# A transformer block with two-expert routing on eight cores: four moves in the order of work

**Profile.** One profiled execution on the slowest core, in us unless ns is written; L12 is line 12 of the kernel. 1 busy time (PEld: TensorE's weight loads), 2 busy tenths in 40 slices (PEclk: granted clock), 3 DMA queues, 4 the chain that ended last, 5 costly groups with the idle time before them and its releaser, 6 DMA issues.

```text
span 1117.5 us, 25367 instructions; the slowest of 8 cores (1105.2 to 1117.5 us)
## 1 busy us (share of the span) xinstructions
PE 1032.8 (92%) x9717; PEld 664.4 (59%) x9793; DVE 601.1 (54%) x897; ACT 516.9 (46%) x1117; POOL 357.8 (32%) x373
## 2 busy tenths in 40 slices
PE   1899898999999999999999999999889599999998
PEld 0355566676777777776776776767654244444443
DVE  2640755576555556436555655553137576767521
ACT  1464554555656556646656566555253103213130
POOL 3340343414421442244244243343211405224010
PEclk9999899999999999999999999999999799999999
DMA  9989638837830785288487478888893644342311
GB/s 206 253 217 168 118 61 138 153 80 150 169 75 24 144 153 103 68 156 156 95 148 146 98 151 149 152 141 149 179 195 124 143 128 137 95 139 68 107 54 67
DMA packets 56104, 146.93 MB, mean 131 GB/s; under 512 B 23271, under 2 KB 23665, under 8 KB 46250
## 3 DMA queue, kind: packets, MB, share of 16 engines
q0 software_dynamic: 36672, 102.62, 49.8%
q1 hardware_dynamic: 19314, 42.69, 11.5%
HBM read 740.05 MB, written 22.81 MB: 683 GB/s over the span
## 4 chain that ended last, share of the span: by engine, by line
PE 83%; DMA 7%; issue 4%; DVE 3%; ACT 2%; POOL 1%; DVEq 0%; POOLq 0%; SPq 0%; ACTq 0%
PE PF L929 25%; PE PF L953 21%; PE PF L1026 10%; PE PF L980 7%; PE PF L702 5%; DMA W<-e1w,CIX 3%; DMA XST<-x 2%; PE PF L688 2%; PE PB L785 2%; PE PF L894 2%; PE PF L811 1%; PE PF L823 1%; DMA W<-f2w 1%; PE PB L832 1%; PE PF L1029 1%
## 5 line engine op out<-in xcount | busy, mean ns | idle before, releaser
L929 PE MATMUL PF<-XGT,W 128*128 128x128 bf16 x4992 | 310.0, 221 | 16.6 <-DMA W<-e1w,CIX 8.9
L929 PEld LDWEIGHTS PF<-XGT,W 128*128 128x128 bf16 x4992 | 292.5, 99 | 27.6 <-issue 20.2
L953 PE MATMUL PF<-W,EHT 128*128 128x512 bf16 x1210 | 280.2, 379 | 4.0 <-ACT EHT L1561 2.1
L1561 ACT ACTIVATE EHT<-PF,BIASP 128x128 bf16<-128x128 f32 x624 | 174.9, 373 | 215.3 <-PE PF L929 215.0
L953 PEld LDWEIGHTS PF<-W,EHT 128*128 128x128 bf16 x1248 | 115.4, 98 | 126.3 <-issue 1.8
L1026 PE MATMUL PF<-W,MID 128*128 128x512 bf16 x498 | 116.5, 384 | 13.7 <-DMA W<-f2w 11.7
L980 PE MATMUL PF<-HT,W 128*128 128x512 bf16 (+1 forms) x519 | 112.4, 372 | 3.5 <-ACT MID L1632 1.6
L566 POOL DMA_INDIRECT W<-e1w,CIX x64 | 79.9, 1249 | 102.1 <-PE PF L929 88.0
L1632 ACT ACTIVATE MID<-PF,CF 128x512 bf16<-128x512 f32 x64 | 43.9, 687 | 128.3 <-PE PF L980 128.3
L1340 DVE TENSOR_REDUCE SMX<-E 120x8 f32<-120x960 bf16 (+1 forms) x36 | 39.6, 1101 | 113.1 <-ACT E L1570 81.9
L566 POOL DMA_INDIRECT W<-e2w,CIX x64 | 65.2, 1018 | 108.1 <-PE PF L953 91.4
(11 more groups left out here) (214 smaller groups left out, 1221.2 us busy)
## 6 DMA issues: line engine op xcount, KB each, us to landing
yd<-YO SPq DMA_DIRECT2D x39, 256.0 KB
XR<-x SPq DMA_DIRECT2D x16, 512.0 KB, 4.2
out<-XA SPq DMA_DIRECT2D x32, 256.0 KB, 2.7
XST<-x SPq DMA_DIRECT2D x10, 512.0 KB, 9.0
xnd<-XT SPq DMA_DIRECT2D x16, 256.0 KB, 5.3
W<-e1w POOLq DMA_DIRECT2D x4, 1024.0 KB
W<-e2w POOLq DMA_DIRECT2D x4, 1024.0 KB
W<-f1w POOLq DMA_DIRECT2D x4, 1024.0 KB
```

The source lines that it names most:

```text
L929: i = e.matmul(bank(n % 2)[:, 128 * mm: 128 * mm + 128], W1[b][:, 2048 * k + 128 * m: 2048 * k + 128 * m + 128], XGT[p % 2][:, 128 * k: 12 ...
L953: i = e.matmul(bank(2 + h2), EHT[:, 128 * k: 128 * k + 128], W2[b][:, 1024 * k + 512 * h2: 1024 * k + 512 * h2 + 512], start=(k == 0), sto ...
L1561: e.activation(EHT[:, 128 * m: 128 * m + 128], bank(n % 2)[:, 128 * (m % 4): 128 * (m % 4) + 128], AF.Silu, bias=BIASP[:, NP * m + p: NP * ...
```

**Starting point.**

| | before |
|---|---|
| median of three runs | 1119.24 us (1117.44 to 1123.35) |
| the profiled execution | 1119.19 us |
| its span, slowest core (4) | 1117.5 us |
| spans of the cores | 1105.2 to 1117.5 us |
| busy: TensorE / VectorE / ScalarE / GpSimd | 92% / 54% / 46% / 32% of the span |
| the chain that ended last | TensorE 83%, DMA 7%, issue 4%, VectorE 3% |
| DMA in the chain, by line | 3% weights of the experts' first layer, 2% x, 1% weights of the feed-forward's second layer |

**Computes.**

```python
def reference(x, ...):                        # x: 8 x 2048 x 1024
    xn = layernorm(x)
    # attention branch
    xi = rmsnorm(xn @ down_w + down_b) * norm1_w              # 512 wide
    o1 = window_attention(xi[..., :256], window 10, shift 5)
    o2 = window_attention(xi[..., 256:], window 20, shift 10)
    r = xn + concat(o1, o2) @ up_w + up_b
    h = rmsnorm(r) * norm2_w
    a = r + gelu(h @ ffn_w1 + ffn_b1) @ ffn_w2 + ffn_b2       # 1024 -> 2048 -> 1024
    # expert branch, 8 experts, the best 2 of each token
    logits = silu(xn @ rw1 + rb1) @ rw2 + rb2
    w = softmax(top2(logits))
    y = xn + sum_e w[e] * (silu(xn @ ew1[e] + eb1[e]) @ ew2[e] + eb2[e])
    return x + a + y
```

**Patch.** Four things. The last tile of a slab is normalised before the next slab's first tile is summed. At block 36 the up projection's weights are issued behind the check for block 37 instead of ahead of it. The feed-forward's units are issued as none at block 36, then 0 and 1 at the start of block 37 and 2 at its end, then 3 to 5 at block 38 (before: 0 at block 36, 1 at block 37, 2 to 5 at block 38); and units 6 and 7 are issued ahead of the second tile's gathers of expert rows, `rows_of(1)`, and no longer behind them. On VectorE the first three `add_experts` stand one `residual` earlier. No arithmetic changes.

```diff
--- before.py
+++ after.py
@@ -617,7 +617,7 @@
                 e.wait_ge(l2_ps, p)
                 reload(p, 2)
                 if g == 7:
-                    for u in range(1, 2) if p < NP - 1 else range(2, 6):
+                    for u in range(0, 2) if p < NP - 1 else range(3, 6):
                         ahead(8, u)
 
             e.wait_ge(l1_ps, 16 * p + 8)
@@ -625,17 +625,17 @@
                 ahead(g + 1, units[0])
             if p + 2 < NP:
                 gather(p + 2)
+            if p + 1 < NP and GROUP[p + 1] == g:
+                e.wait_ge(l1_ps, 16 * (p + 1))
+                reload(p + 1, 1)
             if p == NG:
 
 
                 e.wait_ge(e_s, NG)
                 e.wait_ge(av_ps, NG - 1)
                 e.dma_start(WUP[:, :], CN["uw"].ap()).then_inc(d_up, 16)
-            if p + 1 < NP and GROUP[p + 1] == g:
-                e.wait_ge(l1_ps, 16 * (p + 1))
-                reload(p + 1, 1)
-            if g == 7 and i == 0:
-                ahead(8, 0)
+            if p == NP - 2:
+                ahead(8, 2)
 
             e.wait_ge(l2h_ps, p + 1)
             for u in units[1:]:
@@ -659,12 +659,12 @@
 
         rows_of(0)
         for c in range(NTC):
+            if c == 0:
+
+                ahead(8, 6)
+                ahead(8, 7)
             if c + 1 < NTC:
                 rows_of(c + 1)
-            if c == 0:
-
-                ahead(8, 6)
-                ahead(8, 7)
             if c + 4 < NTC:
                 rstd2(c + 4)
 
@@ -1080,11 +1080,14 @@
                 e.scalar_tensor_tensor(xi, RB[nt % 2][:, :], col("n1c", m, m + 1), xi, ALU.mult,
                                        ALU.mult).then_inc(xin_s, 1)
 
-        moments(0)
-        for c in range(1, NTC):
+
+
+        for c in range(NTC):
             moments(c)
-            normalise(c - 1)
-        normalise(NTC - 1)
+            if c % 4:
+                normalise(c - 1)
+            if c % 4 == 3:
+                normalise(c)
         e.wait_ge(d_cf, 16)
         scale_xi(0)
 
@@ -1440,13 +1443,13 @@
         add_rows(1)
         residual(4)
         add_rows(2)
+        add_experts(0)
         residual(5)
         add_rows(3)
-        add_experts(0)
+        add_experts(1)
         residual(6)
-        add_experts(1)
+        add_experts(2)
         residual(7)
-        add_experts(2)
         add_experts(3)
         for s in range(NNT):
```

More of the change, by code:

```diff
@@ L661, in _ @@
         for c in range(NTC):
-            if c + 1 < NTC:
-                rows_of(c + 1)
             if c == 0:
@@ L667, in _ @@
                 ahead(8, 7)
+            if c + 1 < NTC:
+                rows_of(c + 1)
             if c + 4 < NTC:
```

**Predicted.** TensorE was taken to bound the kernel, through idle stretches the change touches. Start 11.5 plus end 12 minus middle 1 gives 22.5 us off 1119.2, about 1096.5 us, range 1089 to 1106.

**Effect.** Faster: a run takes 0.83% less time than it did.

The changed kernel took 0.9917 of the time before (95% interval 0.989 to 0.9944): 9 us less, where 22.5 us less had been forecast. The median of the runs that the ratio counts is 1108.3 us.

The account below looks back on a forecast made before the run.

Parts of the forecast that it names:

- The start: From kernel start through the router: tile 3 normalised before tile 4's x arrives, with nothing behind it taking the gain back; 11.5 us less.
- the forecast of 10 to 13: At the start: TensorE's down matmuls move 10 to 13 us forward, as tile 3 is transposed and copied by about 21 us.
- the router waited: In the start's stretch: a router wait for a later tile of x may cost 1 us.
- The middle: Blocks 37 and 38: block 37's check wait goes, block 38 waits instead; nets about nothing, 0 to 2 us worse.
- forecast to wait up to about 4: Block 38, begun at 806.65 us before, waits until 806 to 810, its check behind up weights and units 0 and 1.
- The end: Feed-forward's second layer: units 6 and 7 issued at about 844 us land near 860, layer starts at about 873; 12 us less.
- a later VectorE: At the end: VectorE's later residuals may take 1 to 2 us back from the gain.
- the way to a slower kernel: Earlier 2 MB delay the residuals' rows, block 38's check comes late, router's phase waits: about 1122 us; slower given 0.02.

**Why the forecast of 22.5 us less came out as 9 us.**

The start's new order gave 9.5 us, which is nearly the whole of the measured gain; the earlier weights of the feed-forward's second layer were to give another 12 us and gave about 2 on six of the eight cores, since a load that the up projection needs came late behind them. Added up, 9.5 and 2, less what the middle cost (estimated below at 0 to 4 us), agrees with the 9 measured.

**What bounded the kernel** was read rightly: TensorE was idle for 10 to 15 us near the end for the last weights of the feed-forward, and for 13 us at the start for tile 4 of x, a tile that its work didn't need yet.

**The start, forecast at 11.5 us, gave 9.5.** The first down matmul came 11.4 us earlier (32.6 to 21.2 us, means of the cores), inside the forecast of 10 to 13. The first expert matmul came 9.5 us earlier (150.6 to 141.1): the router waited 0.2 to 1.2 us for a tile of x, as had been foreseen. On cores 0 to 3 about 1.1 us of the rest was lost ahead of the router's last logits and about 0.7 us behind the matmuls with the experts' first biases; what took the latter is open. With this reordering alone the kernel took 0.9913 of the time before (0.9881 to 0.9945), and with the whole change 0.9917. So this is the main cause of the measured gain.

**The middle, forecast at 0 to 2 us worse, is not settled in size.** Moving the up weights behind the check of block 37 took away that block's wait of 2.4 to 4.7 us, and block 38, which had waited 2.7 us or less and was forecast to wait up to about 4, then waited 7.5 to 8.9 us, as its check stands behind the up weights and two units of 1 MB. So the two waits together grew from about 5 to about 8 us. The whole stage doesn't show this clearly: it took 677.0 us before and 675.9 us after (means), but 675.7 us with only the start changed and 677.5 to 681.1 us in four other kernels with the changed middle, so the cost is estimated at 0 to 4 us. With the middle put back into a kernel in which those rows come first, the stage was 3.5 us shorter on cores 0 to 3 and the next stretch 2.4 us longer; the kernel's time showed no clear difference.

**The end, forecast at 12 us, is the step that failed: on six of eight cores it gave only the 2 us behind the second layer's start.** The weights did land in time when issued at 825 us instead of 860 (core 0), and their wait of 9.8 to 15.3 us went on every core. From this gain the forecast took off only 1 to 2 us, for a later VectorE. In its sum it put at nothing what the 2 MB would do to a load of 256 KB, the normalised rows of tile 4 that VectorE's `residual(4)` adds, which SyncE issues within 1 us of the same moment. Issued 0.9 us behind the 2 MB of weights it was in use after 16.4 to 19.8 us, and the up projection of tile 5 on TensorE waited 8.9 to 12.3 us. Issued 0.4 to 0.5 us ahead of them, on two cores of the same run, it was in use after 4.8 to 5.5 us and TensorE didn't wait. The forecast had named this delay, as the way to a slower kernel, and given such an outcome a chance of 0.02.

Two more runs show it. Where GpSimd waited for those rows before it issued the weights, the kernel took 0.9826 of the time before (0.9781 to 0.987), 1097.6 us, which is what had been forecast for the change itself (1096.5 us); and the stretch from the feed-forward's first matmul to its second layer took 39.9 to 44.6 us on all cores instead of 50.4 to 53.8 on six of them. And with half the bytes of these weights ahead of the rows (the other half was never loaded), the rows took 9.9 to 11.7 us: the delay grows with the size of what is ahead and is no fixed time.

A page of the Trainium skill, "DMA: Bandwidth & Descriptors", section "Queues, rings and completion order", says that each DMA engine takes turns between its queues by the packet, and drains a whole packet of one queue before it turns to the next. The trace agrees with the turns. These are the packets of the two queues on core 0 of the changed kernel (packets, MB, share of the time of the 16 engines), from 830 to 838 us and then from 838 to 844 us; q0 is GpSimd's queue and q1 is SyncE's:

```profile
q0 software_dynamic: 127, 0.93, 75.6%
q1 hardware_dynamic: 125, 0.50, 21.8%
...
q0 software_dynamic: 113, 0.90, 89.4%
q1 hardware_dynamic: 114, 0.22, 12.1%
```

The two queues moved as many packets as each other. But for a few of some bytes, GpSimd's are the weights, of 8 KB; SyncE's are of 4 KB up to 838 us and of 2 KB behind it. (A packet of the profile is here one partition's part of a load; that it is the same as the page's packet is not shown.) The 4 KB ones are not the rows: they are a tile of x, 512 KB, that SyncE had issued just ahead of them. So the rows, issued at 826.40, stood behind this load in their own queue, and for each packet of both one of 8 KB went as well. In the kernel with half the bytes ahead, where the weights' packets have 4 KB, a like number of SyncE's packets (127) took 5 us instead of 8. Where the rows were issued 0.5 us ahead of the weights, the loads of x and of the rows had moved before most of the weights' packets began, and the rows landed after 5.35 us instead of 19.68.

**The metric is the slowest of eight cores**, and this makes the race count in full. In the runs of the changed kernel that the ratio counts, the fastest core ended at 1081 to 1098 us and the slowest at 1104 to 1118 us: a gain that comes on two cores of eight is none. Which issue comes first hangs on whether the last expert block's store lands before VectorE has added the rows of tile 0; GpSimd waited 4.53 us for that store on core 0, where the weights went first, and 6.24 us on core 1, where the rows did.

**The order of VectorE did more than was foreseen.** That the first three sums of experts stand one residual earlier had been counted as a cost of 1 to 2 us. With the old order put back alone, the kernel took 0.9968 of the time before (0.9933 to 1.0003) instead of 0.9917, as transposes of the next slab waited 2.4 to 4.0 us and the stretch from the second layer's start to the end took 236.2 us instead of 230.6. And with the second layer's weights put back behind the gathers, it alone cut the wait for them to 4.7 to 8.7 us, since it releases those gathers earlier; that kernel took 0.9892 (0.986 to 0.9924). So moving these weights forward gained nothing measurable as it was done.

**What to carry to other kernels.**

Before a large load is moved forward, list the small loads that other queues issue from that moment on, and ask which of them somebody waits for: here one issued a microsecond behind 2 MB was in use only after 16 to 20 us. Count also what stands ahead of the small load in its own queue, since each of those packets took a turn with one of the large load. Order them by a semaphore and not by luck, the small one first. And read such a change on every core: where one core of the same die is 12 us ahead, a race between two issues is a good first guess, and the two cores' timelines side by side show it.

**What the runs showed of the hardware that was not expected.**

- A 256 KB load of SyncE's queue, issued just behind one of 512 KB on the same queue and 0.9 us behind cast loads of GpSimd's queue, was in use after 9.9 to 11.7 us with 1 MB (as bf16) ahead and after 16.4 to 19.8 us with 2 MB, against 4.4 to 6.6 us with nothing ahead.
- While the queues of GpSimd and SyncE both had loads, their packets went one for one, whatever their sizes: 127 beside 125 in 8 us, most of them of 8 KB and of 4 KB, then 113 beside 114 in 6 us, most of 8 KB and of 2 KB (core 0 of the changed kernel).
- A wait of TensorE costs more than its length. Behind the 12.26 us wait its next 8 matmuls of 128x512 took 3.57 us instead of 1.89. The stretches of 16 us behind that point on core 0 and, with no wait ahead, on core 1 of the changed kernel (busy us and instructions of each engine, granted clock, DMA share, GB/s):

```profile
849.00:865.00 16.00, 15.95 (x65) 6.88 (x67) 14.71 (x18) 3.54 (x6) 3.34 (x4) 0.88 0.30 89
...
854.00:870.00 16.00, 16.00 (x84) 7.01 (x83) 15.01 (x17) 1.18 (x2) 6.69 (x8) 1.00 0.31 97
```

  The granted clock was 0.88 on core 0, a part of the stretch at 1.2 GHz and the rest at 2.4; on core 1 it was 1.00, all at 2.4 GHz.
- Where TensorE went without a wait into the second layer, the rest of the kernel took 230.5 to 230.7 us on every core, against 232.0 to 233.5 us behind a wait of 9.8 us or more.
